# Where the rows of x are turned in the two convolution stages of a graph network kernel

## What was changed

The eight matmuls, their bank and ScalarE's read of it go. At step -2 ScalarE issues eight DMAs for a chunk, each turning a 128 x 128 head or tail from `x_parts` into one half of `h2` (read as f16). At step -1 VectorE waits for all eight and adds the halves into `h1`, and ScalarE scales `h1` in place.

```diff
--- before.py
+++ after.py
@@ -175,7 +175,7 @@
 
 def finishing(n):
 
-    return [(m, n - START[m]) for m in range(CHUNKS - 1, FINISHES) if -1 <= n - START[m] <= STEPS]
+    return [(m, n - START[m]) for m in range(CHUNKS - 1, FINISHES) if -2 <= n - START[m] <= STEPS]
 
 
 def chunk_of(m):
@@ -311,6 +311,7 @@
         z = sb("z", [P, CHUNK], f32)
         h1 = sb("h1", [P, CHUNK], f32)
         h2 = sb("h2", [P, CHUNK], f32)
+        xt_pair = h2[:, :].bitcast(f16).rearrange("p (a n) -> p a n", a=2)
         y = sb("y", [P, ROWS, FEAT], f32)
         ysum = sb("ysum", [P, ROWS, FEAT], f32)
         magnitudes = ysum.rearrange("p j f -> p (j f)").bitcast(bf16)
@@ -367,6 +368,7 @@
         s_mm2 = sem("layer2_multiplied")
         s_h2 = sem("h2_ready")
         s_xt = sem("x_transposed")
+        s_xtsum = sem("x_transposed_summed")
         s_xtc = sem("x_transposed_copied")
         s_lin = sem("linear_done")
         s_biased3 = sem("layer3_biased")
@@ -638,13 +640,21 @@
                 else:
                     nc.scalar.activation(x_of(s, chunk_of(f)), y[:, :, :], ACT.Prelu, alpha=SLOPE).then_inc(s_new, 1)
 
+            def transpose_x(f):
+                s, i = f // CHUNKS, chunk_of(f)
+                act.wait_ge(s_xtail, parts_made(s, i))
+                act.wait_ge(s_lin, f)
+                if nth(CONV, s, f % CHUNKS) > 1:
+                    act.wait_ge(s_xtsum, nth(CONV, s, f % CHUNKS) - 1)
+                for a in range(2):
+                    for j in range(ROWS):
+                        act.dma_start(xt_pair[:, a, j * P:(j + 1) * P], x_parts[:, s % 2, i * ROWS + j, a, :],
+                                      transpose=True).then_inc(s_xt, 16)
+
             def x_transposed(f):
                 s = f // CHUNKS
-                act.wait_ge(s_xt, nth(CONV, s, f % CHUNKS))
-
-                act.wait_ge(s_mm2, nth(MLP, LAST, 0) - 1)
-                act.wait_ge(s_lin, f)
-                nc.scalar.activation(h1[:, :], m1[:, :], ACT.Copy,
+                act.wait_ge(s_xtsum, nth(CONV, s, f % CHUNKS))
+                nc.scalar.activation(h1[:, :], h1[:, :], ACT.Copy,
                                      scale=x_undo[:, s % 2, chunk_of(f):chunk_of(f) + 1]).then_inc(s_xtc, 1)
 
             def deviation(f):
@@ -706,6 +716,8 @@
                             layer2(f)
                         if at == 3:
                             layer3(f)
+                    if kind in CONV and at == -2:
+                        transpose_x(f)
                     if kind in CONV and at == -1:
                         x_transposed(f)
                     if kind in NORM and at == (4 if kind == "uv_norm" else 2):
@@ -811,6 +823,13 @@
                 dve.wait_ge(s_xtc, nth(CONV, s, f % CHUNKS))
                 nc.vector.scalar_tensor_tensor(z[:, :], h1[:, :], beta_c[:, 0:1], z[:, :],
                                                ALU.mult, ALU.add).then_inc(s_z, 1)
+
+            def x_transposed_sum(f):
+                k = nth(CONV, f // CHUNKS, f % CHUNKS)
+                dve.wait_ge(s_xt, 16 * 2 * ROWS * k)
+                dve.wait_ge(s_mm2, nth(MLP, LAST, 0) - 1)
+                dve.wait_ge(s_lin, f)
+                nc.vector.tensor_tensor(h1[:, :], xt_pair[:, 0, :], xt_pair[:, 1, :], ALU.add).then_inc(s_xtsum, 1)
 
             def bias3(f):
                 s = f // CHUNKS
@@ -998,6 +1017,9 @@
                     if at == 0:
                         z_of(f)
                 for f, at in finishing(n):
+                    if kind_of(f) in CONV and at == -1:
+                        x_transposed_sum(f)
+                for f, at in finishing(n):
                     kind = kind_of(f)
                     if kind in MLP and at == 3:
                         bias3(f)
@@ -1120,18 +1142,6 @@
                     last = nc.tensor.matmul(to[:, j * P:(j + 1) * P], h2[:, j * P:(j + 1) * P], m(STAGES[s][:2] + "_W3"),
                                             start=True, stop=True)
                 last.then_inc(s_lin, 1)
-
-            def x_transposed(f):
-                s, i = f // CHUNKS, chunk_of(f)
-                pe.wait_ge(s_xtail, parts_made(s, i))
-                pe.wait_ge(s_h2, nth(MLP, LAST, 0) - 1)
-                if nth(CONV, s, f % CHUNKS) > 1:
-                    pe.wait_ge(s_xtc, nth(CONV, s, f % CHUNKS) - 1)
-                for j in range(ROWS):
-                    for a in range(2):
-                        last = nc.tensor.matmul(m1[:, j * P:(j + 1) * P], x_parts[:, s % 2, i * ROWS + j, a, :],
-                                                ident16[:, :], start=a == 0, stop=a == 1)
-                last.then_inc(s_xt, 1)
 
             def linear(f):
                 s = f // CHUNKS
@@ -1208,8 +1218,6 @@
                         if at == 3:
                             layer3(f)
                     else:
-                        if kind in CONV and at == -1:
-                            x_transposed(f)
                         if at == 1:
                             linear(f)
```

## The computation

```python
x = layernorm(x + mlp_rounds(x, adj))                     # uv, vu, uv, vu, uv_norm
# conv1: A' = a*adj with (1 - a) added on its diagonal
x = layernorm(x + relu(inv_degree[:, None] * (A' @ x) @ W1.T + b1))
# conv2
x = layernorm(x + (x @ W_self.T + (adj @ x) @ W_neigh.T + b2))
x = layernorm(x + wavelet_filters(x, adj))                # filter1, relu, filter2, out
```

## Where the time went without the edit

| what | value |
|---|---|
| median of three runs | 2151.26 us (2149.87 to 2151.48) |
| the profiled execution, its own time | 2151.12 us |
| its span | 2149.3 us |
| TensorE busy | 2115.0 us, 98% |
| VectorE busy | 1160.6 us, 54% |
| ScalarE busy | 480.5 us, 22% |
| granted clock, mean | 0.998 |
| 1190 to 1360 us (conv1): TensorE, VectorE busy of 170 us | 169.62, 106.22 |
| 1360 to 1530 us (conv2): TensorE, VectorE busy of 170 us | 170.00, 89.77 |
| DMA engines' busy share in each of these stretches | 0.54 |
| evictions of two products one after the other start at | 1280.30, 1282.89 us |
| VectorE: eviction, step of z in conv1, z in conv2, maximum | 748, 752, 693, 675 ns |

### One profiled run, no edit

The page is one execution under the profiler, slowest core; times in us unless marked ns, Lnnn a source line. Parts: engine busy times, 40 slices in busy tenths (PEclk is TensorE's granted clock), DMA queues, the critical chain, the costliest instruction groups (busy, mean ns, idle before and its releaser), DMA issues.

```text
span 2149.3 us, 33761 instructions
## 1 busy us (share of the span) xinstructions
PE 2115.0 (98%) x13556; PEld 1192.8 (55%) x13556; DVE 1160.6 (54%) x2412; ACT 480.5 (22%) x874; POOL 47.4 (2%) x114
## 2 busy tenths in 40 slices
PE   6999999999999999999999999999999999999998
PEld 5889999954445444444444444554454444444444
DVE  7898888744335334433753764574353353344356
ACT  7988877511002101100210100010000000000000
POOL 0000000000000000000000000000000000000000
PEclk9999999999999999999999999999999999999999
DMA  9999999746653663565366366456637736746693
GB/s 329 393 368 344 328 312 309 261 196 220 239 212 118 243 249 142 210 247 201 139 243 250 114 217 252 162 219 257 243 118 269 262 135 224 266 170 230 257 365 131
DMA packets 114329, 507.58 MB, mean 236 GB/s; under 512 B 12800, under 2 KB 18560, under 8 KB 70272
## 3 DMA queue, kind: packets, MB, share of 16 engines
q1 hardware_dynamic: 112256, 499.14, 63.7%
q0 software_dynamic: 1920, 6.29, 0.9%
HBM read 434.08 MB, written 71.30 MB: 235 GB/s over the span
## 4 chain that ended last, share of the span: by engine, by line
PE 93%; DVE 4%; ACT 1%; issue 1%; DMA 1%; SPq 0%; DVEq 0%; POOL 0%; ACTq 0%
PE bank L1024 27%; PE bank L1026 27%; PE bank L1025 27%; PE bank L1035 4%; PE bank L1120 2%; PE bank L1105 2%; PE bank L1098 2%; DVE blocks L748 1%; PE bank L1153 1%; DMA x_f<-x 1%; DVE blocks L742 1%; DVE y_part L782 0%; ACT ysum L572 0%; PE bank L1151 0%; PE bank L1149 0%
## 5 line engine op out<-in xcount | busy, mean ns | idle before, releaser
L1024 PE MATMUL bank<-blocks,x_parts 128*128 128x512 f16 (+1 forms) x3836 | 1181.6, 323 | 11.1 <-DVE blocks L748 8.5
L1025 PE MATMUL bank<-blocks,x_parts 128*128 128x512 f16 (+1 forms) x3836 | 1181.6, 323 | 0.0
L1026 PE MATMUL bank<-blocks,x_parts 128*128 128x512 f16 (+1 forms) x3836 | 1181.0, 323 | 0.0
L782 DVE SCALAR_TENSOR_TENSOR y_part<-bank,x_undo,y_part 128x512 f32<-128x512 f32 x545 | 408.5, 750 | 715.1 <-PE bank L1026 714.8
L1024 PEld LDWEIGHTS bank<-blocks,x_parts 128*128 128x128 f16 x3836 | 376.2, 98 | 304.7 <-issue 16.5
L1025 PEld LDWEIGHTS bank<-blocks,x_parts 128*128 128x128 f16 x3836 | 376.2, 98 | 298.3 <-issue 21.9
L1026 PEld LDWEIGHTS bank<-blocks,x_parts 128*128 128x128 f16 x3836 | 376.2, 98 | 292.1
L658 ACT ACTIVATE x_parts<-x_f,x_scale 128x512 f16<-128x512 f32 x80 | 57.8, 722 | 647.7 <-DVE x_scale L725 647.7
L748 DVE TENSOR_TENSOR blocks<-bank,blocks 128x512 f16<-128x512 f32 x256 | 172.1, 685 | 39.0 <-ACT blocks L604 37.0
L1035 PE MATMUL bank<-ident,blocks 128*128 128x128 f32 x1024 | 158.7, 279 | 14.6 <-DVE blocks L742 14.4
L604 ACT ACTIVATE blocks<-bank 128x512 f16<-128x512 f32 x256 | 149.8, 596 | 58.1 <-PE bank L1035 54.6
(11 more groups left out here) (86 smaller groups left out, 777.5 us busy)
## 6 DMA issues: line engine op xcount, KB each, us to landing
blocks<-adjT SPq DMA_DIRECT2D x343, 1024.0 KB, 4.8
blocks<-adj SPq DMA_DIRECT2D x128, 512.0 KB, 6.1
adjT<-blocks SPq DMA_DIRECT2D x256, 256.0 KB, 5.7
x_f<-x POOLq DMA_DIRECT2D x16, 256.0 KB, 5.1
x<-x_f POOLq DMA_DIRECT2D x8, 256.0 KB, 3.9
result<-x_f SPq DMA_DIRECT2D x8, 256.0 KB, 4.5
mat<-mats SPq DMA_DIRECT2D x1, 512.0 KB, 6.1
mat<-mats SPq DMA_DIRECT2D x1, 192.0 KB, 4.6
```

The lines of the kernel that those rows point to most:

```text
L782: nc.vector.scalar_tensor_tensor(y_part[:, i, :], src, x_undo[:, s % 2, c:c + 1], y_part[:, i, :], ALU.mult, ALU.add).then_inc(s_evict, 1)
L1024: nc.tensor.matmul(to, x_parts[:, s % 2, k, 0, :], head, start=start, stop=False)
L1025: nc.tensor.matmul(to, x_parts[:, s % 2, k, 0, :], tail, start=False, stop=False)
L1026: return nc.tensor.matmul(to, x_parts[:, s % 2, k, 1, :], head, start=False, stop=stop)
```

## Timing with the edit

Run time went up by 5.2%.

The changed kernel takes 2264.64 us (median of four runs, 2256.98 to 2267.48), against 2151.37 us for the kernel before on the same chip: 1.0522 times as long, interval 1.0509 to 1.0535. That is 113 us slower; 51 us slower had been forecast.

A forecast was written before the change was run, and what follows sets the result against it. The prediction took TensorE to bound both convolution stages: 58 us lost to waits, less 7 saved on removed matmuls, about +51, giving 2202 us. Range: 8 in 10 between 2163 and 2265; slower by over 0.2% at 0.87.

The forecast's parts named there:

- chunks four products apart cannot hide the transposes: In ten of 16 chunks, five per convolution stage, ScalarE issues only after the previous chunk's deviation, so TensorE idles.
- the other six can: The six other chunks have 11 us and more of lead and lose nothing.
- The sum of the waits in terms of L: TensorE idles about L - 1 us per close chunk in conv1, L - 3.4 in conv2; together 10 L - 22, 58 us.
- The reading behind it: In conv1 the deviation ends at 1217.24, at the moment when TensorE's own turn has been read.
- L itself: Landing of a chunk's eight transposing DMAs after the deviation: 6 to 12 us, 8 likeliest; one plain 256 KB DMA took 3.9.
- The 7 us of the removed matmuls: Eight matmuls a chunk leave TensorE's stream, saving 0.45 us per chunk, about 7 us over 16 chunks.

## Looking back

### Why the direction was right and the size was not

The prediction said that the change would cost about 51 us; it cost 113.

The main cause, as the runs show it: in ten of the 16 chunks (the close ones, which follow the chunk before by four products) ScalarE can issue the eight transposing DMAs only after the deviation of the chunk before, a step of its norm, and each holds ScalarE's queue for 1.265 us (median of 128). The last of a chunk has landed 11.1 to 13.4 us after the deviation. So z, which VectorE makes from the turned x, comes late, and TensorE stands still at the linear matmuls that read z, 95.6 us in all; after these waits it runs at half clock for a while, about 25 us more. With no DMAs, the addition reading what was not turned, the kernel took 2147.13 us. With the DMAs issued but none of the chunk's own waited for, it took 2220.11. With four of the eight issued two steps earlier, and the same work, it took 2223.71.

- That chunks four products apart cannot hide the transposes, and that the other six can: right in the main. In the close chunks VectorE waits, and TensorE after it. Of the six wide ones four wait for nothing; one waited 0.75 us and one 3.00, where a landing took 12.28 us with the DMA engines busy 0.85 of the time.
- The sum of the waits in terms of L, the time from the deviation's end to the last landing, 10 L - 22 us: right for conv2, too high for conv1. Over the ten chunks the addition began 12.06 us after the deviation on average (read from the start of ScalarE's scaling, less the 0.73 us between the two), which gives 99 us; the ten waits in the trace are 91.8. In conv2 they are 43.3 where the sum gives 43.0. In conv1 they are 48.5 where it gives 55.6: it let TensorE run out of work 4.75 us after the deviation, and in the changed kernel that took 6.0 us (1224.75 to 1230.75 in one chunk). The reading behind it was loose, too: in the kernel before, ScalarE's copy of TensorE's result began at 1217.14 and lasted 0.67 us, so it was not done when the deviation ended at 1217.24.
- **L itself was the step that failed.** It was put at 8 us, the likeliest value between 6 and 12, from one plain DMA of 256 KB that landed in 3.9 us; it measured 12.06. Eight transposes are not one DMA: 8 x 1.265 = 10.1 us is issue alone, and the last needs 2.4 us and more from the start of its issue to its landing, on top of the seven before it. Four microseconds more in ten chunks are 40 us of the 62 us missed. The Trainium skill, in "DMA: Bandwidth & Descriptors", section "Rules for kernel authors", says that transfers under 64 KB pay mostly overhead and should be made into larger ones. The trace is in line with that: these move 32 KB each, and eight take about 12 us to be there, where a plain 256 KB took 3.3. But these also transpose, and no run here separates the one from the other.
- **A term was missing: the clock.** After each of the ten long waits TensorE ran at half the granted clock: in one chunk of conv1 the eight linear matmuls took 2.08 us where 1.16 is their time at full clock, and matmuls of 512 columns stood 0.43 us apart, for nearly 5 us. Read from start to start, half clock cost 24.8 us in all (the wide chunk that waited 3.00 us included), 13.8 in the linear matmuls and 11.0 in those behind them. With TensorE kept at work through most of the wait by matmuls of no use, the kernel took 2247.61 us instead of 2264.64: 17 us were the clock's, and four of the ten chunks still had a stretch at half clock. The Trainium skill, in "TensorE: Matmul & The Clock Gate", section "Wait — 56ns, not 53.3ns?", has 426.7 and 215.7 ns from start to start at 512 columns, at the low and the high clock; the trace shows 0.43 and 0.215 us.
- The 7 us of the removed matmuls: they did leave TensorE's stream, but even without any DMAs only 3.6 us were won (interval 1.5 to 5.6). In conv2 each close chunk won its 0.45 us. In conv1 a close chunk lost 0.6 us, since VectorE's addition and ScalarE's scaling now stand in turn before z, and z was already just in time.

Together: 95.6 us of waits, less 7 us of matmuls, leaves 25 us of the 113 for the clock, as long as the 24.8 us read from its matmuls. The 62 us missed are 40.6 of L and 24.8 of the clock, 3.8 in the two wide chunks, less the 6.8 us that the sum of the waits had too much. With L at 12 us, the top of its own range, the prediction's sum gives 2242 us; that its stated range reached to 2265 and so holds 2264.64 rests on none of its terms and is luck.

DMA engines held up by the loads are not the main cause: with nobody waiting for the chunk's own transposes to land, 69 of the 113 us stayed. They have a part: the way from the deviation to the addition was 11.1 us where the DMA engines were busy 0.06 and 0.10 of the time, and 13.4 and 12.9 where they were busy 0.44 and 0.46. Against 12.06 on average that is about 1 us in each of ten chunks, an estimate from this pairing alone, since no run took the loads away.

### What to carry to other kernels

The transposing DMAs here cost the issuing engine's queue their issue time, and eight in a row cost it in sequence. Price such a burst as the issues before the last, at the time of one each, plus the way of the last from the start of its issue to its landing (here 7 x 1.265 and 2.4 us or more), and set that against the slack where the result is needed. No run here varied the size of the transposes, so how the issue time goes with it is open. Work taken from the busiest engine helps only if its replacement arrives before that engine asks for it: here 0.45 us of TensorE was exchanged for 12 us of latency at a place that had about 2.4 us to spare in conv1 and 3.4 in conv2 (the 12 us less TensorE's wait). When TensorE is made to wait, look at the clock after the wait too.

### What the runs showed of the hardware

A transposing DMA of a 128 x 128 f16 block from on-chip memory to on-chip memory held ScalarE's queue for 1.265 us (1.11 to 2.80), and ScalarE's next instruction began only after the last issue (0.04 us after it in the kernel that waits for no landing). In the close chunks eight of them in a row, 256 KB, were in place about 12 us after the first was issued, where one plain DMA of 256 KB lands in 3.3 to 3.9 us.

TensorE's waits of 7.8 to 10.9 us, and those of 4.7 to 6.3 us in the kernel that waits for no landing, were followed by half clock from the first matmul on. One of 3.00 us was followed by 1.5 us at full clock (granted 0.99) and then by 3.5 us at half (0.52). Behind 36 matmuls a wait of 2.66 us was followed by full clock (1.00 over 5 us), and one of 1.93 us by half clock, 1.8 us after TensorE had resumed.
